# Query stage of a two-layer attention and expert kernel: combining moved into the tile loop, value scales moved into the sparse loop, new orders on ScalarE

### Which function is being tuned?

```python
x = x + _L0_xattn_ref(_layernorm(x), ctx, ctx, gamma)   # 8 heads, softmax over 512
x = x + _L0_ffn_ref(_layernorm(x), ...)                 # top 2 of 8 experts, weighted sum
x = x + _L1_xattn_ref(_layernorm(x), ctx, Wq, bq, Wkv, bkv, Wp, bp)
x = x + _L1_ffn_ref(_layernorm(x), lut, gate_idx, up_idx, down_idx)

def _L1_xattn_ref(x, cond, Wq, bq, Wkv, bkv, Wp, bp):
    q = (x @ Wq + bq).reshape(1, B * N, H, hd)
    kv = (cond @ Wkv + bkv).reshape(1, -1, 2, H, hd)
    k, v = kv[:, :, 0], kv[:, :, 1]
    ...
    q = _fq_sym(q * scale, axis=-1)     # 8-bit integers, one scale per row and head
    k = _fq_sym(k, axis=-1)
    v = _fq_sym(v, axis=2)              # one scale per column, maximum over all keys
    attn = _fq_unsigned(softmax(q @ k.T), axis=-1)
    return (attn @ v).reshape(B, N, C) @ Wp + bp
```

### Which lines change?

The query stage combines six tiles ahead and then one tile in each step, after the quantization of a tile; the value integers are made two per step in the second half. ScalarE makes the high part of the tile two ahead, and scales Wp in step 8. The value scales are found in the sparse loop at slots 34 and 36, in buffers that are free there. The loads of the values and of Wp wait for eight combined tiles. In the first attention ScalarE copies the turned tile of the step before after the next exponentials, and ahead of the scaling. GpSimd sorts at place 4 instead of 10 of part 5 of the decoding, and gathers at place 10 instead of 4 of part 12.

```diff
--- before.py
+++ after.py
@@ -43,6 +43,7 @@
 MERGES = [(2 * (n % 4) + (n // 4) % 2, n // 8) for n in range(E * WPARTS)]
 SLOTS = (T * TOPK + E * (P - 1)) // P
 YB = 8
+VSCALE = 2 * NT + 2
 KFRONT = 4
 MOE_BELOW = 64000
 XT_BELOW = 71680
@@ -111,6 +112,7 @@
         count = sb(ctx, "count", [P, SLOTS], F32)
 
         lut = sb(ctx, "lut", [P, LUT], F32)
+        vsc = sb(ctx, "vsc", [P, 2, DC], F32)
         ix = sb(ctx, "ix", [P, 2, D], I32)
         pick = sb(ctx, "pick", [P, 3, D], F32)
         dec = sb(ctx, "dec", [P, 2, D], F32)
@@ -175,9 +177,6 @@
                 qp = sb(s2, "qp", [P, 2, D], BF16)
                 qsc = sb(s2, "qsc", [P, 2, H1], F32)
                 qts = sb(s2, "qts", [P, 2, D], BF16)
-                vdg = sb(s2, "vdg", [P, DC, P], F32)
-                vsc = sb(s2, "vsc", [P, 2, DC], F32)
-                rvb = sb(s2, "rvb", [P, D], F32)
                 vii = sb(s2, "vii", [P, 2, D], I16)
                 wr = sb(s2, "wr", [P, DC, D], F32)
                 wH0 = sb(s2, "wH0", [P, DC, D], F32R)
@@ -224,6 +223,7 @@
         kB = X[:, 15]
         vW, vS, vM, vA = XN[:, 8:12], XN[:, 12:14], XN[:, 14], XN[:, 15]
         vC, vB = lB[:, 0], lB[:, 1, 0]
+        vdg, rvb = vA.rearrange("p (c n) -> p c n", c=DC), lB[:, 1, 1]
         x1_d = dram("x1_scratch", (NT, P, D), F32)
         v_d = dram("v_scratch", (NT, P, D), F32)
         kt_d = dram("kt_scratch", (3, D, T), BF16)
@@ -434,7 +434,7 @@
             sp.dma_start(bq[:], a["bq"].partition_broadcast(P)).then_inc(S["bias_in"], 16)
             sp.dma_start(bp[:], a["bp"].partition_broadcast(P)).then_inc(S["bias_in"], 16)
             sp.wait_ge(S["wq_ready"], 1)
-            sp.wait_ge(S["vt_done"], 1)
+            sp.wait_ge(S["combined"], 8)
             for q in range(4):
                 sp.dma_start(VF[:, 4 * q:4 * q + 4], v_d[4 * q:4 * q + 4].rearrange("t p d -> p t d")).then_inc(S["vf_in"], 16)
             weight_in(wr[:], "Wp", 0, "wp_in")
@@ -578,7 +578,7 @@
                         gp.indirect_dma_start(out=yg[:, t % YB, k], out_offset=None, in_=ys_d,
                                               in_offset=bass.IndirectOffsetOnAxis(ap=slot[:, k, t:t + 1], axis=0)).then_inc(S[f"yg_in{t % YB}"], 16)
 
-            between = {5: (10, sort_tokens), 12: (4, results_in)}
+            between = {5: (4, sort_tokens), 12: (10, results_in)}
             for k in range(full + len(CHUNKS)):
                 decode(k, between.get(k))
 
@@ -819,6 +819,19 @@
                     m = nc.tensor.matmul(bank(6), hT[:, j % 2, c], WM[:, bass.ds(e, 1), DC + c].rearrange("p o n -> p (o n)"),
                                          start=(c == 0), stop=(c == GROUP // P - 1))
                 m.then_inc(S["y_done"], 1)
+
+            def v_max_turn():
+                pe.wait_ge(S["vmx_ready"], NT)
+                pe.wait_ge(S["kt_out"], NT)
+                for c in range(DC):
+                    m = nc.tensor.transpose(bank(7)[:, c * P:(c + 1) * P], vM[:, c * P:(c + 1) * P], idf[:])
+                m.then_inc(S["vt_done"], 1)
+
+            def v_scales():
+                pe.wait_ge(S["vdg_ready"], DC)
+                for c in range(DC):
+                    m = nc.tensor.matmul(bank(7)[:, c * P:(c + 1) * P], ones[:], vdg[:, c], start=True, stop=True)
+                m.then_inc(S["svb_done"], 1)
 
             pe.wait_ge(S["owners_ready"], 1)
             pe.wait_ge(S["merged"], E * WPARTS)
@@ -840,19 +853,12 @@
                         k_project(t, j // 2)
                 if j % 2 and j // 2 < NT:
                     v_project(j // 2)
+                if j == VSCALE:
+                    v_max_turn()
+                if j == VSCALE + 2:
+                    v_scales()
                 down0(j, here)
                 here = after
-
-
-            pe.wait_ge(S["vmx_ready"], NT)
-            pe.wait_ge(S["kt_out"], NT)
-            for c in range(DC):
-                m = nc.tensor.transpose(bank(7)[:, c * P:(c + 1) * P], vM[:, c * P:(c + 1) * P], idf[:])
-            m.then_inc(S["vt_done"], 1)
-            pe.wait_ge(S["vdg_ready"], DC)
-            for c in range(DC):
-                m = nc.tensor.matmul(bank(7)[:, c * P:(c + 1) * P], ones[:], vdg[:, c], start=True, stop=True)
-            m.then_inc(S["svb_done"], 1)
 
 
             def qx(t):
@@ -1022,10 +1028,12 @@
             for m in range(4 * NT):
                 if m + 1 < 4 * NT:
                     exp0(m + 1)
+                if m:
+                    turned0(m - 1)
                 scaled0(m)
-                turned0(m)
                 if m == 4:
                     ln_root(act, 2, slice(4, NT))
+            turned0(4 * NT - 1)
 
             ln_root(act, 3)
             for t in range(NT):
@@ -1131,16 +1139,21 @@
             ln_root(act, 4, slice(0, 4))
             q_hi(0)
             q_hi(1)
-            ln_root(act, 5, slice(4, 8))
             for t in range(NT):
-                if 2 <= t + 1 < NT:
-                    q_hi(t + 1)
-                if t in (4, 8):
-                    ln_root(act, 5 + t // 4, slice(4 + t, 8 + t))
                 q_cast(t)
-                v_cast(t)
+                if t + 2 < NT:
+                    q_hi(t + 2)
+                if t % 4 == 1 and t < NT - 4:
+                    ln_root(act, 5 + t // 4, slice(t + 3, t + 7))
                 if t:
                     q_out(t - 1)
+                if t >= NT // 2:
+                    v_cast(2 * t - NT)
+                    v_cast(2 * t - NT + 1)
+                if t == NT // 2:
+                    act.wait_ge(S["wp_in"], 16)
+                    for c in range(DC):
+                        nc.scalar.activation(wr[:, c], wr[:, c], ACT.Copy, scale=vsc[:, 1, c:c + 1]).then_inc(S["wp_scaled"], 1)
             q_out(NT - 1)
 
             act.wait_ge(S["wp_scaled"], DC)
@@ -1518,6 +1531,16 @@
                     v_max(v - 1)
                 if j % 2 and v < NT:
                     v_add(v)
+                if j == VSCALE:
+                    dve.wait_ge(S["vt_done"], 1)
+                    ch.link(nc.vector.tensor_reduce(vsc[:, 0], bank(7).rearrange("p (c n) -> p c n", c=DC), AX.X, ALU.max,
+                                                    apply_absolute_value=True))
+                    ch.link(nc.vector.tensor_scalar(vsc[:, 1], vsc[:, 0], 1.0 / QMAX, SMIN, ALU.mult, ALU.max))
+                    for c in range(DC):
+                        nc.vector.tensor_scalar(vdg[:, c], idf[:], vsc[:, 1, c:c + 1], None, ALU.mult).then_inc(S["vdg_ready"], 1)
+                if j == VSCALE + 2:
+                    dve.wait_ge(S["svb_done"], 1)
+                    ch.link(nc.vector.reciprocal(rvb[:], bank(7)))
             ended()
 
             def combine(t):
@@ -1528,29 +1551,17 @@
                 nc.vector.scalar_tensor_tensor(out=X[:, t], in0=yg[:, t % YB, 1], scalar=wk[:, 1, t:t + 1], in1=X[:, t],
                                                op0=ALU.mult, op1=ALU.add).then_inc(S["combined"], 1)
                 dve.wait_ge(S["combined"], t + 1)
-                return nc.vector.bn_stats(st[:, t], X[:, t])
+                m = nc.vector.bn_stats(st[:, t], X[:, t])
+                if t % 4 == 3:
+                    ch.link(m)
+                    ln_finish(dve, ch, slice(t - 3, t + 1))
 
 
             straight()
             dve.wait_ge(S["wq_hi"], 1)
             nc.vector.tensor_tensor(wL0[:], vW, wH0[:].bitcast(F32), ALU.subtract).then_inc(S["wq_ready"], 1)
-            dve.wait_ge(S["vt_done"], 1)
-            ch.link(nc.vector.tensor_reduce(vsc[:, 0], bank(7).rearrange("p (c n) -> p c n", c=DC), AX.X, ALU.max,
-                                            apply_absolute_value=True))
-            ch.link(nc.vector.tensor_scalar(vsc[:, 1], vsc[:, 0], 1.0 / QMAX, SMIN, ALU.mult, ALU.max))
-            for c in range(DC):
-                nc.vector.tensor_scalar(vdg[:, c], idf[:], vsc[:, 1, c:c + 1], None, ALU.mult).then_inc(S["vdg_ready"], 1)
-            dve.wait_ge(S["svb_done"], 1)
-            ch.link(nc.vector.reciprocal(rvb[:], bank(7)))
-
             dve.wait_ge(S["wq_hi"], 3)
             nc.vector.tensor_tensor(bqr[0:1, 1], bq[0:1], bqr[0:1, 0].bitcast(F32), ALU.subtract).then_inc(S["wq_ready"], 1)
-
-            def combined4(b):
-                for t in range(4 * b, 4 * b + 4):
-                    m = combine(t)
-                ch.link(m)
-                ln_finish(dve, ch, slice(4 * b, 4 * b + 4))
 
             def qn(t):
                 if t % 4 == 0:
@@ -1583,8 +1594,8 @@
                 nc.vector.tensor_tensor(vii[:, t % 2], VF[:, t], rvb[:], ALU.mult).then_inc(S["vi_ready"], 1)
 
             dve.wait_ge(S["x_back"], 64)
-            combined4(0)
-            combined4(1)
+            for t in range(6):
+                combine(t)
             qn(0)
             qn(1)
             q_lo(0)
@@ -1593,14 +1604,12 @@
                     q_lo(t + 1)
                 if t + 2 < NT:
                     qn(t + 2)
-                if t in (1, 4):
```

(11 more changed lines are left out.)

### What does the profiler show before the change?

The page is one execution under the profiler, slowest core; times in us unless marked ns, Lnnn a source line. Parts: engine busy times, 40 slices in busy tenths (PEclk is TensorE's granted clock), DMA queues, the critical chain, the costliest instruction groups (busy, mean ns, idle before and its releaser), DMA issues.

```text
span 2223.2 us, 37598 instructions
## 1 busy us (share of the span) xinstructions
PE 1852.0 (83%) x13990; PEld 1193.9 (54%) x13990; DVE 1557.6 (70%) x2709; ACT 1103.8 (50%) x1688; POOL 1800.8 (81%) x1167
## 2 busy tenths in 40 slices
PE   3888877898888854658888888888888889999997
PEld 1333373344444423435565565565566667777775
DVE  5788747556564348769999999999999684333333
ACT  3666620111111011239999999999999422111120
POOL 7999997999999438999999999999999999960000
PEclk8999956899999986779999999999999999999998
DMA  3454425333333454021010110001110011000002
GB/s 114 147 174 157 153 89 180 104 117 96 107 103 108 163 185 135 24 58 32 28 28 28 42 30 28 28 28 42 30 56 11 11 38 38 8 36 29 13 0 76
DMA packets 102398, 159.75 MB, mean 72 GB/s; under 512 B 43632, under 2 KB 45696, under 8 KB 101456
## 3 DMA queue, kind: packets, MB, share of 16 engines
q1 hardware_dynamic: 91856, 123.55, 17.6%
q0 software_dynamic: 10368, 33.83, 4.4%
HBM read 96.92 MB, written 58.33 MB: 70 GB/s over the span
## 4 chain that ended last, share of the span: by engine, by line
DVE 45%; PE 37%; ACT 8%; issue 5%; DMA 5%; SPq 1%; POOL 0%; DVEq 0%; ACTq 0%
DVE sc L1624 27%; PE PS L282 7%; PE PS L283 6%; PE PS L284 6%; ACT pr L1006 4%; DMA xs<-xs_scratch 3%; PE PS L615 3%; PE PS L747 3%; PE PS L819 2%; DVE pt L1637 2%; ACT pr L1012 2%; PE PS L783 1%; PE PS L721 1%; PE PS L791 1%; PE PS L802 1%
## 5 line engine op out<-in xcount | busy, mean ns | idle before, releaser
L537 POOL TENSOR_SCALAR pick<-ix,lut 128x512 f32<-128x512 int32 (+1 forms) x495 | 996.9, 2015 | 38.9
L555 POOL TENSOR_TENSOR dec<-dec,pick 128x512 f32<-128x512 f32 (+1 forms) x495 | 634.9, 1283 | 34.3
L1624 DVE TENSOR_SCALAR_CACHE_REDUCE sc<-PS,nsq 128x1024 f32<-128x1024 f32 x512 | 634.7, 1277 | 7.3 <-PE PS L910 6.8
L1160 ACT ACTIVATE ei<-sc,nb 128x2048 int16<-128x2048 f32 x256 | 524.0, 2047 | 19.4 <-DVE nb L1629 17.6
L910 PE MATMUL PS<-KS,QS 96*128 96x512 bf16 x1024 | 312.3, 387 | 88.7 <-DVE sc L1624 65.5
L921 PEld LDWEIGHTS PS<-idb,ei 128*128 128x128 bf16 x4096 | 245.0, 98 | 102.8 <-ACT ei L1160 41.1
L921 PE MATMUL PS<-idb,ei 128*128 128x128 bf16 x4096 | 274.7, 220 | 16.7 <-ACT pt L1168 15.2
L1168 ACT COPY pt<-PS 128x512 int32<-128x512 int32 x448 | 250.8, 623 | 0.7 <-PE PS L921 0.7
L1053 ACT COPY xT<-PS 128x512 f32<-128x512 f32 x39 | 22.8, 586 | 340.7 <-PE PS L791 340.7
L934 PEld LDWEIGHTS PS<-VK,pt 128*128 128x128 f16 x4096 | 140.2, 96 | 60.2 <-issue 0.5
L1083 ACT ACTIVATE sg<-PS 128x512 f32<-128x512 f32 (+1 forms) x44 | 26.3, 598 | 274.2 <-PE PS L284 274.1
(11 more groups left out here) (219 smaller groups left out, 3101.2 us busy)
## 6 DMA issues: line engine op xcount, KB each, us to landing
xs_scratch<-WM SPq DMA_DIRECT2D x39, 256.0 KB, 3.8
xs<-xs_scratch SPq DMA_DIRECT2D x39, 256.0 KB, 3.0
WM<-in_gup SPq DMA_DIRECT2D x8, 1024.0 KB, 7.5
ix<-in_idx POOLq DMA_DIRECT2D x30, 256.0 KB, 3.5
w_scratch<-dec POOLq DMA_DIRECT2D x30, 256.0 KB, 2.5
WR<-w_scratch SPq DMA_DIRECT2D x5, 1536.0 KB, 6.3
kt_scratch<-X SPq DMA_DIRECT2D x48, 128.0 KB, 3.0
KS<-kt_scratch SPq DMA_DIRECT2D x48, 128.0 KB, 2.8
```

Of the source, the lines that this page charges most:

```text
L537: return nc.gpsimd.tensor_scalar(dst, here, float(j), lut[:, j:j + 1], ALU.is_equal, ALU.mult)
L555: nc.gpsimd.tensor_tensor(value, value, pick[:, j % 3, 0:n], ALU.add).then_inc(S["pool_own"], 1)
L1160: nc.scalar.activation(ei[:, k % 2], sc[:, k % 4], ACT.Exp, bias=nb[:, k % 4:k % 4 + 1], scale=-1.0, accum_out=es[:, par, q:q + 1]).then_i ...
L1624: nc.vector.tensor_scalar(sc[:, k % 4, half * 1024:(half + 1) * 1024], score_slot(half), nsq[:, par, q:q + 1], FMAX, ALU.mult, ALU.min, ac ...
```

### How fast was the old version?

| | |
|---|---|
| median of 3 runs | 2225.51 us (2224.78 to 2231.66) |
| profiled execution, its own time | 2225.24 us |
| its span | 2223.2 us |
| busy in the span: TensorE, VectorE, ScalarE, GpSimd | 83%, 70%, 50%, 81% |
| mean granted clock of TensorE | 0.93 |

### What happened to the run time?

The edit saved 1.2% of the run time.

| | before | after |
|---|---|---|
| median | 2228.59 us (2224.78 to 2238.28, 4 runs) | 2205.27 us (2199.42 to 2211.61, 4 runs) |
| span of the profiled execution | 2223.2 us | 2202.6 us |
| ratio, 95% interval | | 0.9881 (0.9838 to 0.9924) |

The kernel is 1.2% faster. The head of the page after shows that hardly any work went away: VectorE was busy 1557.6 us before.

What follows compares the result with a forecast made beforehand. The prediction took VectorE to bound the query stage, with stretches of mutual waiting with TensorE. Its terms, 5 + 14 - 3 + 2 = 18 us gained, led to 2207 us, 8 times in 10 within 2193 to 2220.

Steps and rivals of the forecast that it cites:

- The loop (14 us counted): Query tile loop, 131 us: VectorE needs about 110; 14 of those 20 us counted, since TensorE will hold some tiles.
- Six tiles ahead instead of eight (5 us): Start of the query stage: at some 2.5 us per combined tile, the pipeline starts about 5 us earlier.
- The value scales in the sparse loop (-3 us): Sparse loop: the scales' matmuls and 3.36 us reciprocal lie on the slots' chain, about 3 us lost.
- The earlier sort (+2 us): Routing: the sort still waits for the slots, but GpSimd rests while VectorE routes, about 2 us won.
- The first attention (0): First attention: nothing won, as ScalarE makes the same four passes between two turns in either order.
- The way to end slower: Query stage: combines between tiles starve TensorE, its clock halves, tiles cost about 8.5 us, kernel 2233 us; slower 0.06.

### Why was the prediction right, and where its steps were not?

The prediction gave 2207 us (2193 to 2220); the median is 2205.27 us. Its sum was 5 + 14 - 3 + 2 = 18 us off 2225.51 us; between the medians measured beside each other the gain is 23.3 us, between the two traces 20.6 us.

**The main cause.** The tile loop of the query stage fell from 131.4 to 105.2 us because VectorE stopped waiting in it. It worked 100.36 us there before and 99.54 us after; its idle time fell from 31.6 to 6.4 us. Of that, 21.1 us in 13 waits were for ScalarE's high part of the next tile, and none is left; the waits for TensorE inside the loop fell from 7.2 to 2.6 us. Two parts of the change do this together. ScalarE makes the high part right after its cast of the query integers, and VectorE always has work behind those integers that covers the 1.17 us of cast and high part. With ScalarE's old order in the query stage put back into the changed kernel 16.0 us of waits for the high part and 16.4 us of loop came back, and the kernel took 2217.42 us. With the combines put back into blocks eight such waits of up to 1.2 us came back (9.4 us), those for TensorE grew to 5.7 us, the loop took 113.3 us with two combines fewer in it, and the kernel took 2211.61 us. The kernel before with ScalarE's new order alone had waits of 0.57 us instead of up to 1.66, a loop of 116.5 us, and took 2216.76 us, 0.9933 of before. So the order alone is worth about 15 us of the 26.2; the rest came with the combines in the steps, the value integers made in pairs and the scaling of Wp given to ScalarE, of which only the place of the combines was tried by itself.

**The loop (14 us counted).** The cause was named rightly, the wait for the high part with VectorE as the engine that sets the pace; the size was the largest miss. VectorE was reckoned to need 110 us, and only 14 of the 20 us were counted, since TensorE was thought to hold some tiles. VectorE needed 99.5 us. The ten combines cost 2.5 us each, as reckoned, and the three endings of the statistics 7.6 us; the tiles' own work came to 66.5 us, 4.2 us a tile where 5 were reckoned. The 5 us came from a stretch in which the small 128x16 passes took up to 1.55 us, against 0.17 us at their shortest. Such long passes mostly lay beside GpSimd's work: in the loop before, the ten 128x16 scale passes that ran mostly beside its TENSOR_TENSOR took 0.90 us on average, the other 22 took 0.31 us. TensorE's hold did not grow but shrank, from 7.2 to 2.6 us. The term measured 26.2 us. The place of the combines, which the prediction took for a matter of two tiles' lead and of VectorE's total, has its own part in it by covering ScalarE.

**Six tiles ahead instead of eight (5 us).** From the first combine to the first row maximum it was 29.7 us before and 26.1 us after. Within the changed kernel, eight tiles instead of six took 31.8 us: the two tiles are worth 5.7 us, and 2.1 us were given back, 1.4 us of them because the first combine now comes earlier and the next three wait for their gathers.

**The loads (not counted).** The first combine came 9.2 us after the last copy of the sparse loop instead of 14.0 us. The prediction passed over the new wait ahead of the loads of the values and of Wp. With these loads released at once again the stretch took 13.8 us, and 2.6 us of the 4.6 were regained behind it; the net is about 2 us. The gain needs the scales out of the way as well: before, VectorE was at the scales and the biases until 821.4 us, 12.3 us after that copy, so without their move the later loads could have won 1.7 us at most. And with the scales moved but the loads released at once nothing is won here (13.8 us against 14.0): so far the prediction was right that the scales lay under the wait for the gathers. The loads are issued by SyncE and the gathers by GpSimd, and still the loads delay the gathers. By the Trainium skill's page "DMA: Bandwidth & Descriptors", section "Issuing engines are not separate DMA queues", transfers run on the same 16 DMA engines and interleave whichever engine started them; the 4.6 us fit that.

**The value scales in the sparse loop (-3 us).** The last five slots took 1.5 us longer (28.2 to 28.5 us in the two traces with the scales behind the loop, 29.6 to 30.1 us in the five with them inside it, 28.3 and 29.8 us on average). The reciprocal, 3.35 us, fell mostly into a time in which VectorE had nothing to do.

**The earlier sort (+2 us).** GpSimd waits 30.57 us for the slots instead of 7.58, and the routing took 64.0 to 65.3 us with the new places against 65.1 and 66.5 us with the old. About 1 us is likely; with two traces of the old places it isn't shown.

**The first attention (0).** This step failed. It said that ScalarE makes the same four passes between two turns in either order, so that nothing changes. The passes are the same, but each step is 0.06 us longer, 3.79 us instead of 3.73, and over the 64 steps the last turn came 3.6 us later. With the old order put back alone the last turn started at 272.6 us instead of 275.3. The place of the 0.06 us is shown: the exponential starts 1.19 us after the start of the turn that it waits for, the copy 1.13 us. Why an exponential starts later is not settled. By the Trainium skill's page "ScalarE: Activation LUTs", section "What ACT_TABLE_LOAD costs", an ACTIVATE that reads a per-partition operand takes about 93 ns longer than one with immediates; the trace comes near it in the durations (0.69 us with the bias, 0.58 us for the copy, 0.11 us apart), but no run here ties the later start to it.

**What is chance.** Of the difference between the two traces, 3.6 us lost ahead of slot 33 and 4.9 us lost behind the second attention are not put down to the change: over seven kernels that share these stretches (the first but for GpSimd's places) they vary by 14.4 and 7.0 us. A small cost behind the second attention isn't excluded, as the two kernels with most of the old program took 481.9 and 483.1 us there and the five others 482.8 to 488.9. So the 20.6 us between the traces and the 18 us of the sum agree more closely than their terms, and that is luck: a loop gain 12 us too small and a start 3 us too small (8.4 us from the last copy to the first row maximum, where 5 were counted) stood against losses that were left out, 3.6 us in the first attention and 8.5 us that no term stands for.

**The way to end slower.** TensorE was to starve between the combines, and its clock to fall to half. It did not: the granted clock in the loop was 0.77 before and 0.84 after, with 82.5 and 80.8 us of TensorE work.

### What carries over to other kernels?

When two engines hand a tile back and forth, look at what the waiting engine does right after the result that starts the other one: work of its own that depends on nothing there, placed at that point and as long as the other's run, removes the wait without removing any work. Ask for busy time and idle time of the pacing engine in the loop separately; here its work stayed at 100 us, and the 31.6 us of idle time were the room there was. An order that looks free in a loop of 64 steps should be counted to a hundredth of a microsecond per step.

### What did the runs show of the hardware that was not expected?

In the first attention an exponential that waits for a turn on TensorE starts 0.06 us later than a copy that waits for such a turn (1.19 against 1.13 us after the start of the turn). Loads of 5 MB issued by another engine put the first combine behind the gathers off by 4.6 us, but only some 2 us of it reached the first row maximum.
